# A state-space and feed-forward block: the convolution's last tap written three columns further left, its tail copies gathered, its steps spread anew

## The chip, the core and the metric

The kernel runs on one core of one Trainium2 chip. The metric is the device time of one execution in microseconds (us). A profiled execution has a span, from its first to its last instruction, and its own time, which is a little longer.

Five queues work side by side and meet through semaphores: TensorE (PE in the rows; its weight loads are PEld), VectorE (DVE), ScalarE (ACT), GpSimd (POOL) and SyncE (SP), which here only issues DMAs. Each takes its instructions strictly in the order in which they are written.

## The reference, cut to what matters

```python
x_proj, z = jnp.split(x @ W_in + b_in, 2, axis=-1)          # x: 8 x 1024 x 512, E = 1024
xc = conv1d(x_proj, conv_w, causal, 4 taps per channel) + conv_b
def step(h, xt):
    h = jnp.tanh(xt @ A + h)                                  # 16 states
    return h, h @ C.T + Dp * xt
y = jax.nn.sigmoid(z) * scan(step, h0, xc)
x = layernorm(x + y @ W_out + b_out)
n = layernorm(x) * gamma + beta
x = layernorm(x + 0.5 * (silu(n @ w1 + b1) @ w2 + b2))        # w1, w2 dequantised, groups of 128
```

The convolution needs, for each of the 1024 channels, the three values that came before the current stretch of time. They are the tail of the stretch before.

## The kernel before, in words

Time is cut into 16 chunks of 64 positions; a chunk of all 8 sequences is 512 tokens. Channels lie on the 128 partitions, so the 1024 channels of the projection are eight tiles of 128x512, and the 512 model channels are four. The loop runs in 19 rounds. In round r, chunk f = r is projected, convolved and scanned, chunk m = r - 1 is gated and projected back, chunk b = r - 2 passes the feed-forward part, and chunk d = r - 3 gets its last layer norm. All four are present in rounds 3 to 15; round 2 lacks only d; rounds 0 and 1 have no feed-forward work; from round 16 on there is no f and so no convolution.

A round has two parts. In the **projection phase** TensorE computes the eight tiles of `x_proj` (twelve matmuls each), with the transposes for chunks d and b between them. After it come 18 **steps**, s = 0 to 17. In a step TensorE runs four fc1 products of step s and four fc2 products of step s - 2, two matmuls each, and among them twelve matmuls of a tile of z (odd steps) or of the output projection (even steps from 4 on); an odd step up to 13 ends with one more matmul, `ch`. The products write to three PSUM banks of `work` in rotation, so each waits until the reader of the product three before it is done. The reader of an fc1 product is VectorE (`fc1_group`, L769) for three of four, and of an fc2 product VectorE (`fc2_add`, L789) for two of four in steps 3 to 13; ScalarE has the others (L481, L510). At the end of step 8 stands `u_proj` (L1105), which needs the whole convolution of chunk f and starts the scan.

The convolution lies on VectorE. `xp` holds, for each tile and sequence, three columns of tail (0 to 2) and 64 columns of projection. `conv_step(c, pair, j, i)` is one instruction on tile e = 2·pair + i. With four pairs of tiles and five values of j there are 20 double steps, 40 instructions a chunk: j = 0 starts the accumulator (L704), j = 1 and 2 add a tap each (L709), j = 3 copies the tile's last three columns to columns 0 to 2 for the next chunk (L713), and j = 4 adds the last tap and writes the result over the 64 columns (L715). Afterwards `u_proj` and ScalarE's `xc_copy` read the result there.

Two tables set where these lie. `CONV_B` = 11 double steps go to the projection phase, in three pieces between the small vector work of `body`; `CONV_A` sends the other 18 instructions to steps 4 to 8, spread over the four places i = 0 to 3 of a step. In the projection phase VectorE also makes `nT_lo` (L760), the low parts of the feed-forward input: ScalarE's `nT_evac` of the third and fourth piece waits for the first and second `nT_lo`, and the first fc1 products of step 0 wait for all of them. In rounds 0 and 1 VectorE also splits weights (L681, L683).

Of the kernel before, what the change touches and what calls it, by code (L numbers as in the profile page):

```python
# [42 lines left out]
T = 64  # L43
# [29 lines left out]
CONV_A = {4: 4, 5: 4, 6: 4, 7: 4, 8: 2}  # L73
# [23 lines left out]
def conv_in_a(s, i):  # L97

    a, n = 2 * CONV_B + sum(CONV_A.get(q, 0) for q in range(s)), CONV_A.get(s, 0)
    return [(q // 10, q // 2 % 5, q % 2) for q in range(a + (n * i + 3) // 4, a + (n * (i + 1) + 3) // 4)]  # L100
# [55 lines left out]
def seq_block_kernel(nc, xT_d, x_d, win_d, wout_d, q1_d, q2_d, par_d, bout_d, b2_d, a_d, ct_d,  # L156
                     selu_d, selh_d, ident_d, out_d):
    ctx = ExitStack()
    with ctx:
# [3 lines left out]
        def sem(name):  # L163
            return ctx.enter_context(nc.semaphore(name))
# [71 lines left out]
        s_conv = sem("conv_step")  # L236
        s_xc = sem("x_conv_copied")
# [190 lines left out]
        def _(act):  # L428
# [7 lines left out]
            def xp_evac(c, e):  # L436
                act.wait_ge(s_xp_ps, nth(c, 8, e + 1))
                if ran(c - 1):
                    act.wait_ge(s_xc, nth(c - 1, 8, e + 1))
                nc.scalar.activation(xp[:, e, :, PAD:PAD + T], heads(work[XP_BANK[e]][:, :]), ACT.Identity,  # L440
                                     bias=col(COL_BIN + e), scale=1.0 / W_SCALE).then_inc(s_xp, 1)

            def xc_copy(c, e):
                act.wait_ge(s_conv, nth(c, 5 * KE, 10 * (e // 2) + 9 + e % 2))
                if ran(c - 1):
                    act.wait_ge(s_v, nth(c - 1, 8, e + 1))
                nc.scalar.activation(xc[:, e, :, :], xp[:, e, :, PAD:PAD + T], ACT.Copy).then_inc(s_xc, 1)
# [201 lines left out]
        def _(dve):  # L649
# [41 lines left out]
            def conv_step(c, pair, j, i):  # L691


                per, at = 5 * KE, 10 * pair
# [13 lines left out]
                if j < KC - 1:  # L708
                    nc.vector.scalar_tensor_tensor(acc, x[:, :, j:j + T], col(COL_CW + KC * e + j), acc,  # L709
                                                   ALU.mult, ALU.add).then_inc(s_conv, 1)  # L710
                elif j == KC - 1:

                    nc.vector.tensor_copy(x[:, :, 0:PAD], x[:, :, T:T + PAD]).then_inc(s_conv, 1)  # L713
                else:
                    nc.vector.scalar_tensor_tensor(x[:, :, PAD:PAD + T], x[:, :, PAD:PAD + T],  # L715
                                                   col(COL_CW + KC * e + PAD), acc,
                                                   ALU.mult, ALU.add).then_inc(s_conv, 1)

# [105 lines left out]
            def conv_b(R, a, z):  # L824
                if R.has_f:
                    for n in range(a, z):
                        for i in range(2):
                            conv_step(R.f, n // 5, n % 5, i)

            def body(R):  # L830

                if R.has_b:
                    for t in range(TT):
                        residual(R.b, t)
                        ln_stats(R.b, 0, xr, s_r, t)
                    ln_finish(R.b, 0)
                conv_b(R, 0, 1)
# [7 lines left out]
                if R.has_b:  # L845
                    for k in range(2):
                        nT_lo(R.b, k)
                conv_b(R, 9, CONV_B)
# [8 lines left out]
                for s in range(STEPS):  # L857
# [4 lines left out]
                    for i in range(KD):  # L862
# [13 lines left out]
                        if R.has_f:  # L876
                            for pair, j, tile in conv_in_a(s, i):
                                conv_step(R.f, pair, j, tile)
                        if R.has_m and s % 2 == 0 and GATE_POOL <= s // 2 < KE:
# [103 lines left out]
        def _(pe):  # L983
# [111 lines left out]
            def u_proj(R):  # L1095
# [3 lines left out]
                pe.wait_ge(s_conv, nth(R.f, 5 * KE, 5 * KE))  # L1099
# [3 lines left out]
                for e in range(KE):  # L1103
                    q = 32 * (e % 4)
                    mm = nc.tensor.matmul(bank(R.f, "u", 0)[q:q + 32, :], a_sb[:, e, :], xp[:, e, :, PAD:PAD + T],  # L1105
# [205 lines left out]
```

## Time and profile before

| | |
|---|---|
| median of 3 runs | 2296.9 us (2295.44 to 2297.74) |
| profiled execution: own time | 2297.38 us |
| profiled execution: span | 2295.6 us |
| TensorE busy | 2125.9 us, 93% |
| VectorE busy | 1845.3 us, 80% |
| ScalarE busy | 1618.0 us, 70% |
| GpSimd busy | 1244.5 us, 54% |
| chain that ended last | TensorE 70%, VectorE 13%, issue 10%, ScalarE 5% |
| one round with all parts (start of `u_proj` to start of the next) | 136.8 us |

A matmul of 512 columns is shown with about 380 ns, but the next starts about 216 ns after it, so the starts tell how fast TensorE goes and a gap between starts of more than 216 ns is lost time. Shares of the whole span mix stages with different limits; the stages of a round are to be read apart.

### The profile page before, as it was taken

Reading aid. Unit: us, or ns where it says so; the run is one execution under the profiler, and the core shown is the slowest. Engines: PE = TensorE matmul, PEld = TensorE weight load, DVE = VectorE, ACT = ScalarE, POOL = GpSimd, SP = SyncE. Lnnn points to the kernel's source line nnn. Section 1 sums busy time; section 2 is a strip of 40 time slices with the busy share of each in tenths; the row PEclk is TensorE's granted clock in tenths of the full one; section 3 lists DMA queues with packets and bytes.
Section 4 is the critical chain, followed back from the end, with each engine's and each line's share of the span. In section 5 each row is a group of like instructions: output and inputs, shape, how many; then the busy total and the mean of one; then the engine's idle time right before and its main releaser. Section 6 shows DMA issues by size and latency. Waiting matters only on the chain.

```text
span 2295.6 us, 32183 instructions
## 1 busy us (share of the span) xinstructions
PE 2125.9 (93%) x10112; PEld 933.6 (41%) x10112; DVE 1845.3 (80%) x2882; ACT 1618.0 (70%) x3217; POOL 1244.5 (54%) x975
## 2 busy tenths in 40 slices
PE   5879999999999999999999999999999999997977
PEld 2334443434444343444434444343444434343432
DVE  6568788897878889787887978889787888976777
ACT  2556777768677676777768777676867768676656
POOL 0335636466463655646466463646636375564746
PEclk8899999999999999999999999999999999998989
DMA  4310000001010000101000000000101000000100
GB/s 156 134 59 1 29 10 37 19 19 37 1 47 10 28 28 19 38 1 47 10 28 29 19 28 10 28 29 19 38 1 47 10 28 29 19 19 1 38 2 36
DMA packets 14825, 68.15 MB, mean 30 GB/s; under 512 B 1936, under 2 KB 2576, under 8 KB 9408
## 3 DMA queue, kind: packets, MB, share of 16 engines
q1 hardware_dynamic: 14656, 66.10, 8.1%
q8 instruction: 81, 1.33, 0.2%
q14 instruction: 88, 0.72, 0.1%
HBM read 49.32 MB, written 16.78 MB: 29 GB/s over the span
## 4 chain that ended last, share of the span: by engine, by line
PE 70%; DVE 13%; issue 10%; ACT 5%; POOL 1%; DMA 1%; DVEq 0%; ACTq 0%; POOLq 0%; SPq 0%
PE work L986 8%; PE work L987 8%; PE work L988 8%; PE work L1083 8%; PE work L1071 7%; PE work L1072 7%; PE work L1084 7%; DVE ffn_tmp L769 4%; PE acc L988 4%; PE acc L986 4%; PE acc L987 4%; DVE conv_acc L709 3%; DVE zT L789 2%; PE work L1105 1%; PE work L1117 1%
## 5 line engine op out<-in xcount | busy, mean ns | idle before, releaser
L769 DVE SCALAR_TENSOR_TENSOR ffn_tmp<-work,par,ffn_tmp 128x512 f32<-128x512 f32 x768 | 572.2, 745 | 147.9 <-PE work L1072 121.6
L924 POOL TENSOR_TENSOR zT<-zT,tmp 128x512 f32<-128x512 f32 x416 | 541.4, 1310 | 219.9 <-ACT tmp L510 216.4
L917 POOL TENSOR_TENSOR f_ring<-ffn_tmp,f_ring 128x512 f16<-128x512 f32 x256 | 314.1, 1227 | 462.5 <-ACT f_ring L495 462.4
L789 DVE SCALAR_TENSOR_TENSOR zT<-work,par,zT 128x512 f32<-128x512 f32 x544 | 403.8, 743 | 147.4 <-PE work L1084 147.3
L510 ACT ACTIVATE tmp<-work,par 128x512 f32<-128x512 f32 x416 | 284.0, 683 | 281.7 <-PE work L1084 281.3
L1083 PE MATMUL work<-f_ring,q 128*128 128x512 f16 x1024 | 390.4, 381 | 55.1 <-DVE ffn_tmp L769 41.1
L986 PE MATMUL work<-xT_ring,win 128*128 128x512 f16 x1024 | 393.3, 384 | 40.2 <-DVE xT_ring L688 19.9
L1071 PE MATMUL work<-nT,q 128*128 128x512 f16 x1024 | 391.5, 382 | 22.1 <-ACT zT L503 8.0
L987 PE MATMUL work<-xT_ring,win 128*128 128x512 f16 x1024 | 392.5, 383 | 0.0
L988 PE MATMUL work<-xT_ring,win 128*128 128x512 f16 x1024 | 392.1, 383 | 0.0
L1072 PE MATMUL work<-nT,q 128*128 128x512 f16 x1024 | 390.4, 381 | 0.0
L1084 PE MATMUL work<-f_ring,q 128*128 128x512 f16 x1024 | 388.0, 379 | 0.0
L537 ACT ACTIVATE h_sb<-h_sb,u_sb 128x1 f32<-128x1 f32 x1024 | 299.7, 293 | 27.8
L709 DVE SCALAR_TENSOR_TENSOR conv_acc<-xp,par,conv_acc 128x512 f32<-128x512 f32 x256 | 241.5, 978 | 0.0
L934 POOL TENSOR_TENSOR y_ring<-gy,y_ring 128x512 f16<-128x512 f32 x128 | 149.6, 1169 | 166.1 <-DVE y_ring L822 166.1
L481 ACT ACTIVATE ffn_tmp<-work,par 128x512 f32<-128x512 f32 x256 | 198.0, 774 | 57.1 <-PE work L1072 55.6
L1083 PEld LDWEIGHTS work<-f_ring,q 128*128 128x128 f16 x1024 | 99.4, 97 | 283.2 <-DVE ffn_tmp L769 107.7
L986 PE MATMUL acc<-wout,y_ring 128*128 128x512 f16 x512 | 194.0, 379 | 0.7 <-POOL y_ring L934 0.7
L988 PE MATMUL acc<-wout,y_ring 128*128 128x512 f16 x512 | 194.0, 379 | 0.0
L987 PE MATMUL acc<-wout,y_ring 128*128 128x512 f16 x512 | 194.0, 379 | 0.0
L1071 PEld LDWEIGHTS work<-nT,q 128*128 128x128 f16 x1024 | 100.3, 98 | 191.2 <-DVE ffn_tmp L769 26.8
L986 PEld LDWEIGHTS work<-xT_ring,win 128*128 128x128 f16 x1024 | 101.7, 99 | 183.4 <-issue 41.9
(87 smaller groups left out, 2897.2 us busy)
## 6 DMA issues: line engine op xcount, KB each, us to landing
conv_acc<-xT_dram SPq DMA_DIRECT2D x32, 512.0 KB, 3.7
xr<-x_dram SPq DMA_DIRECT2D x16, 1024.0 KB, 4.9
out_dram<-x1b SPq DMA_DIRECT2D x15, 1024.0 KB, 3.8
x1b<-q_dram SPq DMA_DIRECT2D x4, 1024.0 KB, 4.8
ffn_tmp<-q_dram SPq DMA_DIRECT2D x4, 1024.0 KB, 4.9
x1b<-win_dram SPq DMA_DIRECT2D x2, 1024.0 KB, 8.1
ffn_tmp<-win_dram SPq DMA_DIRECT2D x2, 1024.0 KB, 6.4
x1b<-wout_dram SPq DMA_DIRECT2D x1, 1024.0 KB, 4.8
```

The lines of the kernel that those rows point to most:

```text
L709: nc.vector.scalar_tensor_tensor(acc, x[:, :, j:j + T], col(COL_CW + KC * e + j), acc, ALU.mult, ALU.add).then_inc(s_conv, 1)
L769: nc.vector.scalar_tensor_tensor(fa[:, s % 2, :], bank(c, "fc1", (s, g))[:, :], col(COL_S1 + KD * s + g), fa[:, s % 2, :], ALU.mult, ALU.a ...
L789: nc.vector.scalar_tensor_tensor(zT[:, m, :], src[:, :], scale, zT[:, m, :], ALU.mult, ALU.add).then_inc(s_zd, 1)
L917: nc.gpsimd.tensor_tensor(f_ring[:, s % 3, 1, :], fs[:, s % 2, :], f_ring[:, s % 3, 0, :], ALU.subtract).then_inc(s_flo, 1)
L924: nc.gpsimd.tensor_tensor(zT[:, m, :], zT[:, m, :], tmp[:, m - 2, :], ALU.add).then_inc(s_zp, 1)
L986: nc.tensor.matmul(out, lhs_hi, rhs_hi, start=start, stop=False)
L987: nc.tensor.matmul(out, lhs_hi, rhs_lo, start=False, stop=False)
L988: return nc.tensor.matmul(out, lhs_lo, rhs_hi, start=False, stop=stop)
L1071: nc.tensor.matmul(out, w, nT[:, 0, g, :], start=True, stop=False)
L1072: nc.tensor.matmul(out, w, nT[:, 1, g, :], start=False, stop=True).then_inc(s_p1, 1)
L1083: nc.tensor.matmul(out, w, f_ring[:, k % 3, 0, :], start=True, stop=False)
L1084: nc.tensor.matmul(out, w, f_ring[:, k % 3, 1, :], start=False, stop=True).then_inc(s_p2, 1)
```

## The change

The last tap no longer writes over its own input columns. It reads columns 3 to 66 and writes columns 0 to 63. So the tail (columns 64 to 66) is still there afterwards, the old tail in columns 0 to 2 is gone once the last tap has read past it, and the copy of the tail for the next chunk can come later. The double step j = 3 that copied falls away: 16 double steps are left, 32 instructions a chunk. `u_proj` and `xc_copy` read columns 0 to 63.

The tail copies become `keep_tail`, one instruction for four tiles, twice a chunk: the first half at the end of step 10, the second in the next round's projection phase, ahead of the convolution. Each waits until `u_proj` and `xc_copy` have read the result. ScalarE's `xp_evac` gets one more wait, for the half that holds its tile.

`CONV_B` stays 11, but its eleven double steps are all taps now. `CONV_A` sends two instructions to each of steps 4 to 8, at places i = 0 and i = 2. The pieces of `nT_lo` move: one after the ninth double step, one after the tenth, two after the eleventh.

```diff
-CONV_A = {4: 4, 5: 4, 6: 4, 7: 4, 8: 2}
+CONV_A = {4: 2, 5: 2, 6: 2, 7: 2, 8: 2}
+STEP_PAD = 10
...
-    return [(q // 10, q // 2 % 5, q % 2) for q in range(a + (n * i + 3) // 4, a + (n * (i + 1) + 3) // 4)]
+    return [(q // 8, q // 2 % 4, q % 2) for q in range(a + (n * i + 3) // 4, a + (n * (i + 1) + 3) // 4)]
...
                     act.wait_ge(s_xc, nth(c - 1, 8, e + 1))
+                    act.wait_ge(s_pad, nth(c - 1, 2, 1 + e // (KE // 2)))
...
-                nc.scalar.activation(xc[:, e, :, :], xp[:, e, :, PAD:PAD + T], ACT.Copy).then_inc(s_xc, 1)
+                nc.scalar.activation(xc[:, e, :, :], xp[:, e, :, 0:T], ACT.Copy).then_inc(s_xc, 1)
...
-                elif j == KC - 1:
-
-                    nc.vector.tensor_copy(x[:, :, 0:PAD], x[:, :, T:T + PAD]).then_inc(s_conv, 1)
                 else:
-                    nc.vector.scalar_tensor_tensor(x[:, :, PAD:PAD + T], x[:, :, PAD:PAD + T],
+
+                    nc.vector.scalar_tensor_tensor(x[:, :, 0:T], x[:, :, PAD:PAD + T],
                                                    col(COL_CW + KC * e + PAD), acc,
                                                    ALU.mult, ALU.add).then_inc(s_conv, 1)
+
+            def keep_tail(c, half):
+
+                e = slice(half * KE // 2, (half + 1) * KE // 2)
+                dve.wait_ge(s_u_ps, nth(c, 1, 1))
+                dve.wait_ge(s_xc, nth(c, 8, (half + 1) * KE // 2))
+                nc.vector.tensor_copy(xp[:, e, :, 0:PAD], xp[:, e, :, T:T + PAD]).then_inc(s_pad, 1)
...
+                if R.has_f and R.has_m:
+                    keep_tail(R.m, 1)
                 conv_b(R, 0, 1)
...
-                    for k in range(2):
-                        nT_lo(R.b, k)
-                conv_b(R, 9, CONV_B)
+                    nT_lo(R.b, 0)
+                conv_b(R, 9, 10)
+                if R.has_b:
+                    nT_lo(R.b, 1)
+                conv_b(R, 10, CONV_B)
...
+                        if R.has_f and R.has_next and s == STEP_PAD and i == 3:
+                            keep_tail(R.f, 0)
...
-                    mm = nc.tensor.matmul(bank(R.f, "u", 0)[q:q + 32, :], a_sb[:, e, :], xp[:, e, :, PAD:PAD + T],
+                    mm = nc.tensor.matmul(bank(R.f, "u", 0)[q:q + 32, :], a_sb[:, e, :], xp[:, e, :, 0:T],
```

VectorE in the projection phase of a round that has all parts, before; `conv_acc` and `xp` are the convolution, `nT<-tmp,nT` is `nT_lo`, `h_hi` and `h_lo` are the parts of the scan's states:

```order
L713 COPY xp<-xp 128x8x3 x2
L796 CAST h_hi<-h_sb 128x64
L798 TENSOR_TENSOR h_lo<-h_sb,h_hi 128x64
L715 SCALAR_TENSOR_TENSOR xp<-xp,par,conv_acc 128x8x64 x2
L704 TENSOR_SCALAR conv_acc<-xp,par 128x512 x2
L709 SCALAR_TENSOR_TENSOR conv_acc<-xp,par,conv_acc 128x512 x4
L713 COPY xp<-xp 128x8x3 x2
L760 TENSOR_TENSOR nT<-tmp,nT 128x512 x2
L715 SCALAR_TENSOR_TENSOR xp<-xp,par,conv_acc 128x8x64 x2
L704 TENSOR_SCALAR conv_acc<-xp,par 128x512 x2
L760 TENSOR_TENSOR nT<-tmp,nT 128x512 x2
```

The same stretch of VectorE now, where L707, L712, L716 and L768 are what L704, L709, L715 and L760 were:

```order
L716 SCALAR_TENSOR_TENSOR xp<-xp,par,conv_acc 128x8x64 x2
L804 CAST h_hi<-h_sb 128x64
L806 TENSOR_TENSOR h_lo<-h_sb,h_hi 128x64
L707 TENSOR_SCALAR conv_acc<-xp,par 128x512 x2
L712 SCALAR_TENSOR_TENSOR conv_acc<-xp,par,conv_acc 128x512 x4
L716 SCALAR_TENSOR_TENSOR xp<-xp,par,conv_acc 128x8x64 x2
L707 TENSOR_SCALAR conv_acc<-xp,par 128x512 x2
L768 TENSOR_TENSOR nT<-tmp,nT 128x512
L712 SCALAR_TENSOR_TENSOR conv_acc<-xp,par,conv_acc 128x512 x2
L768 TENSOR_TENSOR nT<-tmp,nT 128x512
L712 SCALAR_TENSOR_TENSOR conv_acc<-xp,par,conv_acc 128x512 x2
L768 TENSOR_TENSOR nT<-tmp,nT 128x512 x2
```

Here two more taps of each of two pairs stand ahead of the end of the phase, the two pairs of copies are gone, and the four `nT_lo` are divided one, one and two.

VectorE in step 4 before, with the PSUM buffer of each read (`work0` to `work2`); the row `nmr` is the shift of a layer norm that ends the step:

```order
L789 SCALAR_TENSOR_TENSOR zT<-work1,par,zT 128x512
L709 SCALAR_TENSOR_TENSOR conv_acc<-xp,par,conv_acc 128x512
L769 SCALAR_TENSOR_TENSOR ffn_tmp<-work2,par,ffn_tmp 128x512
L789 SCALAR_TENSOR_TENSOR zT<-work0,par,zT 128x512
L709 SCALAR_TENSOR_TENSOR conv_acc<-xp,par,conv_acc 128x512
L769 SCALAR_TENSOR_TENSOR ffn_tmp<-work1,par,ffn_tmp 128x512
L709 SCALAR_TENSOR_TENSOR conv_acc<-xp,par,conv_acc 128x512
L769 SCALAR_TENSOR_TENSOR ffn_tmp<-work0,par,ffn_tmp 128x512
L709 SCALAR_TENSOR_TENSOR conv_acc<-xp,par,conv_acc 128x512
L741 SCALAR_TENSOR_TENSOR nmr<-mv,rstd 128x4
```

The same step of VectorE now:

```order
L797 SCALAR_TENSOR_TENSOR zT<-work1,par,zT 128x512
L716 SCALAR_TENSOR_TENSOR xp<-xp,par,conv_acc 128x8x64
L777 SCALAR_TENSOR_TENSOR ffn_tmp<-work2,par,ffn_tmp 128x512
L797 SCALAR_TENSOR_TENSOR zT<-work0,par,zT 128x512
L777 SCALAR_TENSOR_TENSOR ffn_tmp<-work1,par,ffn_tmp 128x512
L716 SCALAR_TENSOR_TENSOR xp<-xp,par,conv_acc 128x8x64
L777 SCALAR_TENSOR_TENSOR ffn_tmp<-work0,par,ffn_tmp 128x512
L749 SCALAR_TENSOR_TENSOR nmr<-mv,rstd 128x4
```

Two of the four convolution instructions are gone from between the PSUM reads; those at places i = 1 and i = 3 are the ones that left.

## Rows read from the trace of the kernel before

**Rows 1.** Stretches: length; busy PE, PEld, DVE, ACT, POOL (x count); clock; DMA share, GB/s.

```profile
1250.20:1274.90 24.70, 24.02 (x140) 12.83 (x139) 20.82 (x45) 19.11 (x42) 5.81 (x4) 1.00 0.01 1
...
1295.30:1332.00 36.70, 32.95 (x148) 12.79 (x148) 36.27 (x53) 23.62 (x38) 27.77 (x21) 1.00 0.07 29
1332.00:1387.10 55.10, 54.58 (x266) 24.43 (x266) 39.82 (x58) 44.88 (x100) 36.04 (x30) 1.00 0.12 39
```

**Rows 2.** TensorE's timeline of one round: start, us, instruction, [idle before <-releaser].

```profile
1251.92 0.38 PE L986 MATMUL work<-xT_ring,win 128*128 128x512 f16 x1 [0.68 <-DVE xT_ring L688]
...
1265.30 0.38 PE L988 MATMUL work<-xT_ring,win 128*128 128x512 f16 x1
...
1295.36 0.38 PE L986 MATMUL acc<-wout,y_ring 128*128 128x512 f16 x1
...
1302.31 0.39 PE L1083 MATMUL work<-f_ring,q 128*128 128x512 f16 x1 [0.87 <-DVE ffn_tmp L769]
...
1325.51 0.38 PE L986 MATMUL acc<-wout,y_ring 128*128 128x512 f16 x1
...
1331.96 1.93 PE L1105 MATMUL work<-xp,a_sb 128*32 128x512 f32 x16
```

**Rows 3.** Convolution instructions of steps 4 to 8: line, form, count, busy us, mean ns.

```profile
L709 DVE SCALAR_TENSOR_TENSOR conv_acc<-xp,par,conv_acc 128x512 f32<-128x512 f32 x8 | 9.8, 1220 | 0.0
...
L715 DVE SCALAR_TENSOR_TENSOR xp<-xp,par,conv_acc 128x512 f32<-128x512 f32 x4 | 3.7, 931 | 0.0
...
L704 DVE TENSOR_SCALAR conv_acc<-xp,par 128x512 f32<-128x512 f32 x2 | 1.8, 912 | 0.0
L713 DVE COPY xp<-xp 128x24 f32<-128x24 f32 x4 | 1.7, 435 | 0.0
```

**Rows 4.** VectorE's timeline in steps 4 and 5: two taps, and one's successor.

```profile
1300.28 1.31 DVE L709 SCALAR_TENSOR_TENSOR conv_acc<-xp,par,conv_acc 128x512 f32<-128x512 f32 x1
...
1309.79 0.73 DVE L715 SCALAR_TENSOR_TENSOR xp<-xp,par,conv_acc 128x512 f32<-128x512 f32 x1
1310.45 0.74 DVE L769 SCALAR_TENSOR_TENSOR ffn_tmp<-work,par,ffn_tmp 128x512 f32<-128x512 f32 x1
```

**Rows 5.** GpSimd's timeline at the same two places.

```profile
1299.89 1.15 POOL L917 TENSOR_TENSOR f_ring<-ffn_tmp,f_ring 128x512 f16<-128x512 f32 x1
...
1309.93 3.41 POOL L924 TENSOR_TENSOR zT<-zT,tmp 128x512 f32<-128x512 f32 x2 [2.16 <-ACT tmp L510]
```

**Rows 6.** VectorE's timeline in the projection phase.

```profile
1259.61 0.24 DVE L741 SCALAR_TENSOR_TENSOR nmr<-mv,rstd 128x4 f32<-128x4 f32 x2 [1.08 <-POOL rstd L907]
...
1267.87 0.29 DVE L713 COPY xp<-xp 128x24 f32<-128x24 f32 x2
1270.11 0.69 DVE L760 TENSOR_TENSOR nT<-tmp,nT 128x512 f16<-128x512 f32 x1 [1.94 <-ACT tmp L473]
...
1274.29 1.45 DVE L760 TENSOR_TENSOR nT<-tmp,nT 128x512 f16<-128x512 f32 x2
```

**Rows 7.** ScalarE's timeline there: evacuation of tile 5, fourth `nT_evac`.

```profile
1266.79 0.68 ACT L440 ACTIVATE xp<-work,par 128x512 f32<-128x512 f32 x1
...
1273.56 0.78 ACT L471 ACTIVATE nT<-work,par 128x512 f16<-128x512 f32 x1
```

**Rows 8.** VectorE's timeline in the steps of round 1.

```profile
106.38 7.07 DVE L709 SCALAR_TENSOR_TENSOR conv_acc<-xp,par,conv_acc 128x512 f32<-128x512 f32 x4
113.37 1.94 DVE L713 COPY xp<-xp 128x24 f32<-128x24 f32 x2
...
126.80 0.29 DVE L713 COPY xp<-xp 128x24 f32<-128x24 f32 x2
```

**Rows 9.** TensorE's timeline in round 1.

```profile
91.33 0.21 PE L1127 MATMUL work<-h_hi,selh 128*48 128x64 f16 x1 [1.15 <-DVE h_lo L798]
...
119.38 0.38 PE L988 MATMUL acc<-wout,y_ring 128*128 128x512 f16 x1
129.21 3.64 PE L1105 MATMUL work<-xp,a_sb 128*32 128x512 f32 x16 [9.45 <-DVE xp L715]
```

More of the change, by code:

```diff
@@ L236, in seq_block_kernel @@
         s_conv = sem("conv_step")
+        s_pad = sem("conv_tail_kept")
         s_xc = sem("x_conv_copied")
@@ L443, in xc_copy @@
             def xc_copy(c, e):
-                act.wait_ge(s_conv, nth(c, 5 * KE, 10 * (e // 2) + 9 + e % 2))
+                act.wait_ge(s_conv, nth(c, 4 * KE, 8 * (e // 2) + 7 + e % 2))
                 if ran(c - 1):
                     act.wait_ge(s_v, nth(c - 1, 8, e + 1))
-                nc.scalar.activation(xc[:, e, :, :], xp[:, e, :, PAD:PAD + T], ACT.Copy).then_inc(s_xc, 1)
+                nc.scalar.activation(xc[:, e, :, :], xp[:, e, :, 0:T], ACT.Copy).then_inc(s_xc, 1)
             def ln_apply(c, n, t, dst, src, done):
@@ L691, in conv_step @@
             def conv_step(c, pair, j, i):
-                per, at = 5 * KE, 10 * pair
+                per, at = 4 * KE, 8 * pair
                 e = 2 * pair + i
@@ L827, in conv_b @@
                         for i in range(2):
-                            conv_step(R.f, n // 5, n % 5, i)
+                            conv_step(R.f, n // 4, n % 4, i)
             def body(R):
@@ L1098, in u_proj @@
                     pe.wait_ge(s_const, 16 * 7)
-                pe.wait_ge(s_conv, nth(R.f, 5 * KE, 5 * KE))
+                pe.wait_ge(s_conv, nth(R.f, 4 * KE, 4 * KE))
                 before = bank_before(R, "u", 0)
```

## The prediction

> **What bounds the kernel now.** I read the busy time by stretch first, for one round that has all parts; the other such rounds repeat it to a few hundredths of a us. Steps 9 to 17 (the stretch 1332.00 to 1387.10) hold TensorE busy for 54.58 of 55.10 us: TensorE sets the pace. In the projection phase (1250.20 to 1274.90) it is busy for 24.02 of 24.70. In steps 4 to 8 (1295.30 to 1332.00) it has only 32.95 of 36.70, while VectorE is busy for 36.27 [rows 1]. There VectorE is the bound.
>
> TensorE's timeline says how much that costs. The 63 matmuls from 1251.92 to 1265.30 start 62 intervals apart, so one takes 13.38 / 62 = 0.216 us when nothing waits. Steps 4 to 8 have 3 x 28 + 2 x 29 = 142 matmuls, which is 30.64 us; from the first at 1295.36 to `u_proj` at 1331.96 there are 36.60 us [rows 2]. So **5.96 us a round are lost** in these five steps. The largest loss is the wait of 0.87 at 1302.31 for VectorE's `fc1_group` (L769) [rows 2], which had a convolution tap ahead of it in the queue: with three PSUM banks in rotation, a reader that comes late holds the next product but two.
>
> Next the forms of VectorE in that stretch. Fourteen taps (L709, L715, L704) and four tail copies (L713) take 9.8 + 3.7 + 1.8 + 1.7 = 17.0 us [rows 3]. A tap has two prices. The one at 1300.28 takes 1.31 us [rows 4] and began while a GpSimd operation ran from 1299.89 to 1301.04; the one at 1309.79 takes 0.73 and found GpSimd idle for 2.16 us, until 1309.93 [rows 5]. Its successor starts at 1310.45, so it holds the queue for 0.66 [rows 4]. The projection phase has little GpSimd work (5.81 us [rows 1], all of it at the start), so taps are cheap there.
>
> **The change part by part, steps 4 to 8.** Four taps and four copies leave. The ten taps that stay are the last tap of pair 2 (two L715) and all of pair 3 (two L704, four L709, two L715). So four L709 at 1.22 and four copies at 0.435 go [rows 3]; each overlaps its successor by 0.07, as above, which makes 4 x 1.15 + 4 x 0.365 = 6.06 us. VectorE's 36.27 become 30.2, just under TensorE's 30.64: TensorE becomes the bound again, with a VectorE that is nearly full and must be on time.
>
> What remains lost is read from step 8, which had two instructions, at i = 0 and i = 2, already before. It took 1331.96 - 1325.51 = 6.45 us [rows 2] for 28 matmuls, 6.05: 0.40 lost, of which a part came over from the overloaded step 7. Five steps like it lose 2.0 us at most; I take 0.28 a step, 1.4 in all. **Gain 4.5 us a round.** Bounds: if the steps become as smooth as 9 to 17, which lose 0.52 in their whole stretch [rows 1], the gain is 5.96 - 0.5 = 5.5. If every remaining tap is as dear as the one at 1300.28, it holds the queue for 1.24; ten cost 12.4 where the mixture above costs 2 x 0.84 + 4 x 1.15 + 4 x 0.86 = 9.7, VectorE needs 30.2 + 2.7 = 32.9 and sets the pace again: 36.3 - 32.9 = 3.4.
>
> The Trainium skill's page "SBUF — State Buffer" (section "Who interferes with whom") says that a VectorE instruction with two SBUF inputs shares a port pair with a GpSimd instruction that reads SBUF, that whoever starts first holds it, and that the other waits in full. Rows 4 and 5 agree (1.31 beside GpSimd, 0.73 alone). If every remaining tap met such an operation, the time would be that of rival (a), 2247; by the mixture of the rows it is the forecast.
>
> Shorter steps make the remaining taps dearer: GpSimd's 27.77 us [rows 1] fill 76% of 36.7 us but 87% of 32. Scaling the part above 0.66 of a tap by 87/76 adds 10 x 0.31 x 0.14 = 0.4 us to VectorE, within the bounds; it is a reason not to take less than 1.4 for what remains lost.
>
> **Projection phase.** Eleven double steps become 22 taps where there were 18 taps and four copies. Ahead of the first `nT_lo` stand 18 taps where 14 taps and four copies did: plus 4 x 0.66, minus two pairs of copies at about 0.2 (the last at 1267.87, 0.29 for two, overlapping), so 2.2 us. They are covered: VectorE waited 1.94 us before the first `nT_lo` at 1270.11 [rows 6], and part of the added pair is a start of pair 2 at 0.5 a tap rather than 0.66. By the queue's order I get 1269.9 to 1270.4 for it. Its inputs are in time: tile 5 is evacuated from 1266.79 on [rows 7], and the tap that reads it comes after 1269. From 1270.8 a pair of taps takes 1.3, so the second `nT_lo` ends at 1272.8, 0.7 later than now and still ahead of the fourth `nT_evac` at 1273.56 [rows 7], which needs it. Another pair takes 1.3, to 1274.1, and the last two `nT_lo` can start as now, at 1274.29 [rows 6]. Cost on TensorE: nothing. Without that cover it would be up to 2.2 us a round.
>
> `keep_tail` is priced by the nearest row, a copy of 24 elements at about 0.1 us of queue alone (0.29 for two with their overlap) [rows 6] and 0.435 beside GpSimd [rows 3]; with 96 elements I take 0.2, with 1.3 (a whole GpSimd operation) as the upper end. The one in the projection phase lies ahead of a wait of 1.08 us for GpSimd's rstd at 1259.61 [rows 6]; the one in step 10 in a stretch where VectorE is busy for 39.82 of 55.10 us [rows 1]. Nothing for both. Their waits (`u_proj`, `xc_copy` of the tiles) end in the same queue order at step 8 and step 16, long before; behind them would stand the convolution and `y_hi`. ScalarE's new wait is for a copy at about 1257.5 where the tile's evacuation comes after 1262: nothing. The last tap's shifted write stays one instruction on the same tile with the same count, so its row is kept (L715), neither gain nor loss.
>
> **Rounds 0 and 1** have no feed-forward work. In round 0 only the last pair's copies lie ahead of `u_proj`: 0.2 us. In round 1 VectorE runs the second part of the convolution without a gap up to `u_proj`, for which TensorE, done at 119.6, waits 9.45 us until 129.21 [rows 9]. Four L709 (7.07), two copies (1.94) and two more (0.29) leave that chain [rows 8]: 9.3 us. In exchange 4 x 0.66 = 2.65 us of taps enter the projection phase, where `h_lo` behind them is waited for at 91.33 [rows 9], so they lie on the path. Net 6.65, and TensorE then arrives at 119.6 + 2.65 = 122.3, so the wait is nearly gone. `u_proj` itself took 3.64 after that wait and takes 1.93 in a steady round [rows 2, 9]; I add 1.3 for it and take **8 us**. Bounds: 2 if the removed instructions were worth only their undisturbed 4 x 0.66 + 2.2, and 10.
>
> **Sum.** Rounds 2 to 15, fourteen of them, have convolution and feed-forward together: 14 x 4.5 = 63. With 8 and 0.2: 71. The profiled execution took 2297.4 us (span 2295.6, 1.8 around it); its median is 0.5 lower. 2297.4 - 71 = 2226.
>
> **Rivals.** (a) VectorE stays the bound in steps 4 to 8, because each remaining tap meets a GpSimd operation as the one at 1300.28 did: 3.4 a round and 3 in round 1, 2297.4 - 50.6 = 2247. For it: VectorE's 30.2 against 30.64 leaves no room. Against: step 8. (b) The steps become smooth: 14 x 5.5 + 10 = 87, 2210. Against it: the tap at i = 0 still stands ahead of the first `fc1_group`. (c) Slower: the added taps delay the last `nT_lo` and the first fc1 products wait. TensorE loses from the point where VectorE is more than 0.7 us late there and the sum turns at about 5.2 us. That would need the 22 taps at the price of steps 4 to 8, 0.4 dearer each, 9 us late: 8.5 lost, 4 more than gained, 14 x 4 = 56 slower, 2345 with round 1. Against it: GpSimd has nothing to do there after its rstd. (d) The loss is not VectorE's queue and another wait takes its place (ScalarE's `fc1_first`, busy for 23.62 of 36.70 [rows 1], whose reads stand behind its own silu work): only round 1 gains, 2289 to 2295; within 0.2% (4.6 us, about what a measurement can tell) only if round 1 fails too.
>
> **How the numbers follow.** Forecast (3.9 to 5.1 a round) 0.62, (a) 0.18, (b) 0.12, (c) 0.04, (d) 0.04, of which half within 0.2%. Faster: 0.62 + 0.18 + 0.12 + 0.02 = 0.94; same 0.02; slower 0.04. The range runs from (b) to a little above (a), 2210 to 2248, which leaves out (c), (d) and the tails of (a) and (b).
>
> **What would show it.** Right: steps 4 to 8 of a round in about 32 us from the first output-projection matmul to `u_proj`, a round of 132.3 instead of 136.8, VectorE no longer busy without a break there, the first `nT_lo` still waiting for ScalarE or just in time, and fc1 of step 0 as early after the projection as before. In round 1 `u_proj` at about 122.5. Wrong: VectorE full through steps 4 to 8 at a mean tap above 1.2 (a), or idle time of TensorE at the start of step 0 put down to `nT` (c), or waits for ScalarE in steps 4 to 8 (d).

## The result, and the profile after

| | before | after |
|---|---|---|
| median, on the same chip | 2296.2 us (2293.2 to 2297.7) | 2242.0 us (2241.1 to 2242.9) |
| ratio | 1 | 0.9765 (0.9749 to 0.9782) |
| span of the profiled execution | 2295.6 us | 2240.8 us |
| one round with all parts, `u_proj` to `u_proj` | 136.75 us | 133.0 us |
| VectorE busy | 1845.3 us | 1787.0 us |
| share of VectorE in the chain that ended last | 13% | 8% |

The change makes the kernel faster by 54 us; 71 were forecast. The answer to [rows 1] first: busy time by stretch, after, for the projection phase, steps 4 to 8 and steps 9 to 17 of one round (columns as there).

```profile
1218.90:1243.60 24.70, 24.02 (x140) 12.84 (x139) 23.14 (x46) 19.12 (x42) 5.56 (x4) 1.00 0.00 1
1263.80:1297.00 33.20, 31.83 (x144) 13.48 (x142) 30.21 (x45) 23.50 (x38) 27.29 (x21) 1.00 0.08 33
1297.10:1352.00 54.90, 54.43 (x265) 24.31 (x266) 39.73 (x59) 44.77 (x100) 35.96 (x30) 1.00 0.12 39
```

The projection phase has 2.3 us more of VectorE work and TensorE's 24.02 us are unchanged. In steps 4 to 8 VectorE went from 36.27 to 30.21 us and is no longer full, yet TensorE is still not busy throughout. TensorE's timeline there, after, answers to [rows 2]:

```profile
1264.04 0.38 PE L1000 MATMUL acc<-wout,y_ring 128*128 128x512 f16 x1
...
1274.96 0.39 PE L1097 MATMUL work<-f_ring,q 128*128 128x512 f16 x1 [0.29 <-DVE ffn_tmp L777]
...
1288.32 0.39 PE L1097 MATMUL work<-f_ring,q 128*128 128x512 f16 x1 [0.56 <-DVE ffn_tmp L777]
...
1294.97 0.39 PE L1097 MATMUL work<-f_ring,q 128*128 128x512 f16 x1 [0.23 <-DVE ffn_tmp L777]
...
1297.02 1.93 PE L1119 MATMUL work<-xp,a_sb 128*32 128x512 f32 x16
```

From 1264.04 to `u_proj` there are 32.98 us for the same 142 matmuls, 30.64 us: **2.3 us a round are still lost**, where 5.96 were lost before and 1.4 forecast. By the gaps between starts the losses of steps 4 to 8 are 0.31, 0.46, 0.31, 0.72 and 0.38, one in each step, always at the first fc2 matmul of place i = 2 (L1097), which waits for `fc1_group(1)` (L777). That reader stands right behind the tap at i = 0 in VectorE's queue.

The forms of VectorE in this stretch, after, against [rows 3] (line, form, count, busy us, mean ns, idle before and its releaser):

```profile
L797 DVE SCALAR_TENSOR_TENSOR zT<-work,par,zT 128x512 f32<-128x512 f32 x10 | 7.4, 741 | 2.7 <-PE work L1098 2.7
L712 DVE SCALAR_TENSOR_TENSOR conv_acc<-xp,par,conv_acc 128x512 f32<-128x512 f32 x4 | 4.5, 1127 | 0.0
L716 DVE SCALAR_TENSOR_TENSOR xp<-xp,par,conv_acc 128x512 f32<-128x512 f32 x4 | 3.9, 983 | 0.0
...
L707 DVE TENSOR_SCALAR conv_acc<-xp,par 128x512 f32<-128x512 f32 x2 | 2.0, 996 | 0.0
```

Ten taps take 10.4 us, 1.04 each, and VectorE now idles 2.7 us, waiting for TensorE. But the mean hides a pattern. VectorE's timeline of step 5, after, with the first tap of step 6, and GpSimd's at the same places:

```profile
1272.78 1.46 DVE L707 TENSOR_SCALAR conv_acc<-xp,par 128x512 f32<-128x512 f32 x1
1274.16 0.74 DVE L777 SCALAR_TENSOR_TENSOR ffn_tmp<-work,par,ffn_tmp 128x512 f32<-128x512 f32 x1
...
1276.14 0.53 DVE L707 TENSOR_SCALAR conv_acc<-xp,par 128x512 f32<-128x512 f32 x1
...
1279.51 1.31 DVE L712 SCALAR_TENSOR_TENSOR conv_acc<-xp,par,conv_acc 128x512 f32<-128x512 f32 x1
```

```profile
1272.69 1.26 POOL L944 TENSOR_TENSOR gy<-gth,gy 128x512 f32<-128x512 f32 x1
...
1279.10 1.17 POOL L948 TENSOR_TENSOR y_ring<-gy,y_ring 128x512 f16<-128x512 f32 x1
```

The tap at i = 0 starts at 1272.78, 0.09 behind GpSimd's gate product, and takes 1.46 us; the one at i = 2 takes 0.53. It is so in all five steps of this round: the taps at i = 0 take 1.07, 1.46, 1.31, 1.73 and 1.39 us, those at i = 2 0.74, 0.53, 0.73, 0.73 and 0.74. Each time the dear one begins beside GpSimd's gate (L944), 0.1 us after it in odd steps, or `y_lo` (L948), 0.3 to 0.6 us after it in even steps. What it pays is the rest of that operation: the tap at 1279.51 ends at 1280.82, 0.55 us after `y_lo` does (1280.27). Each of the 52 two-input taps of rounds 3 to 15 that began with at least 0.5 us of a GpSimd operation left ends 0.55 us behind that operation, whether 0.51 or 1.18 us of it remained.

VectorE in the projection phase, after, against [rows 6]:

```profile
1226.21 0.21 DVE L725 COPY xp<-xp 128x96 f32<-128x96 f32 x1
...
1228.06 0.23 DVE L749 SCALAR_TENSOR_TENSOR nmr<-mv,rstd 128x4 f32<-128x4 f32 x2 [0.74 <-POOL rstd L921]
...
1238.79 0.69 DVE L768 TENSOR_TENSOR nT<-tmp,nT 128x512 f16<-128x512 f32 x1 [0.35 <-ACT tmp L476]
...
1243.73 0.69 DVE L768 TENSOR_TENSOR nT<-tmp,nT 128x512 f16<-128x512 f32 x1 [0.40 <-ACT tmp L476]
```

`keep_tail` takes 0.21 us ahead of a wait that is left at 0.74. The first and the last `nT_lo` still wait for ScalarE. TensorE runs from the projection into fc1 of step 0 without a gap, as before; the fourth product waits 0.25 us for ScalarE's read of the first, as before.

Round 1 is the other surprise. VectorE, GpSimd and TensorE there, after, against [rows 8, 9]:

```profile
109.16 3.11 DVE L716 SCALAR_TENSOR_TENSOR xp<-xp,par,conv_acc 128x512 f32<-128x512 f32 x2
112.19 3.51 DVE L707 TENSOR_SCALAR conv_acc<-xp,par 128x512 f32<-128x512 f32 x2
...
116.29 7.24 DVE L712 SCALAR_TENSOR_TENSOR conv_acc<-xp,par,conv_acc 128x512 f32<-128x512 f32 x4
...
124.11 3.27 DVE L716 SCALAR_TENSOR_TENSOR xp<-xp,par,conv_acc 128x512 f32<-128x512 f32 x2
```

```profile
118.99 2.33 POOL L959 TENSOR_SCALAR q<-x1b 128x2048 f16<-128x2048 int32 x1
...
121.29 1.69 POOL L944 TENSOR_TENSOR gy<-gth,gy 128x512 f32<-128x512 f32 x1
122.95 2.33 POOL L959 TENSOR_SCALAR q<-ffn_tmp 128x2048 f16<-128x2048 int32 x1
```

```profile
93.72 0.25 PE L1141 MATMUL work<-h_hi,selh 128*48 128x64 f16 x1 [5.17 <-DVE h_lo L806]
...
127.44 3.22 PE L1119 MATMUL work<-xp,a_sb 128*32 128x512 f32 x16 [5.14 <-DVE xp L716]
```

`u_proj` starts at 127.44 where it started at 129.21; about 122.5 was forecast. GpSimd works there without a break from 105.92 to 126.83, and all ten taps of round 1's steps begin beside one of its operations: five beside a conversion of the feed-forward weights (L959), five beside the gate product or `y_lo`. They take 17.1 us, 1.7 each.

### The profile page after: what moved, and what is told of

Read it like the earlier page. It is cut to its first block, busy times and chain, and to the rows that moved or that the text cites. A ratio compares the mean times of both kernels' runs of the same rounds, so it can differ in the third digit from the quotient of the medians.

```text
span 2240.8 us, 32115 instructions
## 1 busy us (share of the span) xinstructions
PE 2104.5 (94%) x10112; PEld 940.7 (42%) x10112; DVE 1787.0 (80%) x2784; ACT 1616.3 (72%) x3217; POOL 1233.1 (55%) x975
## 4 chain that ended last, share of the span: by engine, by line
PE 74%; issue 9%; DVE 8%; ACT 6%; POOL 1%; DMA 1%; DVEq 0%; ACTq 0%; POOLq 0%; SPq 0%
PE work L1097 9%; PE work L1000 8%; PE work L1001 8%; PE work L1002 8%; PE work L1098 8%; PE work L1085 8%; PE work L1086 7%; PE acc L1002 4%; PE acc L1000 4%; PE acc L1001 4%; DVE ffn_tmp L777 3%; PE work L1119 1%; DVE zT L797 1%; PE work L1131 1%; PE acc L1033 1%
## 5 line engine op out<-in xcount | busy, mean ns | idle before, releaser
L777 DVE SCALAR_TENSOR_TENSOR ffn_tmp<-work,par,ffn_tmp 128x512 f32<-128x512 f32 x768 | 572.2, 745 | 148.2 <-PE work L1086 121.3
L1097 PE MATMUL work<-f_ring,q 128*128 128x512 f16 x1024 | 390.1, 381 | 30.3 <-DVE ffn_tmp L777 15.6
L948 POOL TENSOR_TENSOR y_ring<-gy,y_ring 128x512 f16<-128x512 f32 x128 | 150.1, 1173 | 163.0 <-DVE y_ring L830 163.0
L712 DVE SCALAR_TENSOR_TENSOR conv_acc<-xp,par,conv_acc 128x512 f32<-128x512 f32 x256 | 205.2, 845 | 0.0
L1097 PEld LDWEIGHTS work<-f_ring,q 128*128 128x128 f16 x1024 | 99.5, 97 | 232.4 <-DVE ffn_tmp L777 69.1
```

The lines of the kernel that those rows point to most:

```text
L777: nc.vector.scalar_tensor_tensor(fa[:, s % 2, :], bank(c, "fc1", (s, g))[:, :], col(COL_S1 + KD * s + g), fa[:, s % 2, :], ALU.mult, ALU.a ...
L1097: nc.tensor.matmul(out, w, f_ring[:, k % 3, 0, :], start=True, stop=False)
```

## The experiments

The theory after the result: what counts is not how much vector work lies in steps 4 to 8, but whether a tap starts while GpSimd works and stands ahead of a reader that TensorE needs soon. The runs take the change apart first, and then test this. All rounds below are `u_proj` to `u_proj` in the steady rounds.

**The copies alone.** The four tail copies a round leave steps 4 to 8, the four taps stay there. All four `nT_lo` follow the ninth double step.

```
-CONV_B = 11
-CONV_A = {4: 2, 5: 2, 6: 2, 7: 2, 8: 2}
+CONV_B = 9
+CONV_A = {4: 3, 5: 3, 6: 3, 7: 3, 8: 2}
...
```

> One part of the change alone: the shifted last tap and the gathered tail copies, while the projection phase keeps its 18 taps (nine double steps) and steps 4 to 8 keep their 14 (3, 3, 3, 3, 2 a step). Theory (what TensorE loses is the VectorE queue ahead of its PSUM readers): four copies of 0.365 us of queue leave, 1.5 of the 5.96 us lost a round; 14 x 1.5 plus 2 in round 1 makes 2296 - 23 = 2273 us. Rival (the copies cost little, since two of the four take 0.08 us of queue and fall where nothing waits): under 0.8 a round, 2285 us or more.

Measured: 2288.4 us, ratio 0.9971 (0.9962 to 0.9981), a round of 136.3. The rival held: removing the copies alone is worth 0.5 us a round, a third of the 1.46 that the forecast counted for them. TensorE still loses 5.54 us in steps 4 to 8 (36.18 us from the first output-projection matmul to `u_proj`, less 30.64). TensorE, VectorE and GpSimd at one of the gaps:

```profile
1311.43 0.38 PE L1091 MATMUL work<-f_ring,q 128*128 128x512 f16 x1 [0.76 <-DVE ffn_tmp L777]
```

```profile
1308.86 1.77 DVE L712 SCALAR_TENSOR_TENSOR conv_acc<-xp,par,conv_acc 128x512 f32<-128x512 f32 x1
1310.55 0.74 DVE L777 SCALAR_TENSOR_TENSOR ffn_tmp<-work,par,ffn_tmp 128x512 f32<-128x512 f32 x1
```

```profile
1308.82 1.26 POOL L932 TENSOR_TENSOR zT<-zT,tmp 128x512 f32<-128x512 f32 x1 [0.82 <-ACT tmp L513]
```

The tap that starts 0.04 us behind a GpSimd operation takes 1.77 us, and TensorE waits 0.76 for the reader behind it.

**The taps alone.** The kernel before, with four more taps a round in the projection phase and all copies kept; the four `nT_lo` are divided one, one and two, as in the change.

```
-CONV_B = 11
-CONV_A = {4: 4, 5: 4, 6: 4, 7: 4, 8: 2}
+CONV_B = 13
+CONV_A = {4: 3, 5: 3, 6: 3, 7: 3, 8: 2}
...
```

> The other part alone, on the kernel before: tail copies stay per tile, but 13 of its 20 double steps (22 taps and four copies) lie in the projection phase and 14 instructions (ten taps, four copies; 3, 3, 3, 3, 2 a step) in steps 4 to 8. Theory (queue): four taps of 1.15 leave steps 4 to 8; with the copies still in the queue some 3.2 us a round are lost there, 2.8 gained; 14 x 2.8 plus 1 in round 1: 2256 us. Rival (the sum of VectorE's work decides, 4.6 less than 36.3 is near TensorE's 30.6): 4.5 a round, 2232 us. If the phase's cover does not hold with the copies left in, the gain is below 2 a round, 2268 us or more.

Measured: 2259.9 us, ratio 0.9852 (0.9837 to 0.9867), a round of 134.2. The theory held. The taps bring 2.5 us a round, the copies 0.5, both together 3.7: the two together bring more than their sum. In both partial runs steps 4 to 7 have their three instructions at places i = 0 to 2, which is neither the order before nor the one after, so the two prices are not of the copies and the taps alone. TensorE's loss in steps 4 to 8 is 3.48 us (34.12 less 30.64), 2.48 less than before, so the whole gain of the round lies there and the projection phase took the added taps in this form too.

**The same taps at other places.** The changed kernel, with the two taps of steps 4 to 7 at i = 2 and 3 where they stood at 0 and 2.

```
+PLACES = {4: (2, 3), 5: (2, 3), 6: (2, 3), 7: (2, 3), 8: (0, 2)}
...
-    return [(q // 8, q // 2 % 4, q % 2) for q in range(a + (n * i + 3) // 4, a + (n * (i + 1) + 3) // 4)]
+    at = PLACES[s].index(i) if n and i in PLACES[s] else n
+    return [(q // 8, q // 2 % 4, q % 2) for q in range(a + at, a + min(at + 1, n))]
```

> The changed kernel with the two taps of steps 4 to 7 at places i = 2 and 3 in place of 0 and 2; step 8 stays at 0 and 2. Theory (a tap at i = 0 starts while GpSimd is at work, takes 1.1 to 1.7 us, and stands ahead of the fc1 reader that TensorE needs next): losses of 0.30, 0.46, 0.30 and 0.71 us in steps 4 to 7 fall to 0.1 or 0.2 each; 1.1 us a round less, 2242 - 15 = 2227 us. Rival (what counts is how much work VectorE has in the five steps, not where): 2242 us within 2.

Measured: 2220.1 us, ratio 0.9675 (0.9661 to 0.969), a round of 131.4. Not one instruction was removed or added, and some 22 us went. The loss in steps 4 to 8 fell from 2.3 to 0.65 us, and 0.55 of that is one gap, in step 8, where the tap at i = 0 was left. TensorE, VectorE and GpSimd there:

```profile
1280.21 0.39 PE L1099 MATMUL work<-f_ring,q 128*128 128x512 f16 x1 [0.39 <-DVE ffn_tmp L779]
```

```profile
1277.94 1.55 DVE L718 SCALAR_TENSOR_TENSOR xp<-xp,par,conv_acc 128x512 f32<-128x512 f32 x1
```

```profile
1277.79 1.15 POOL L950 TENSOR_TENSOR y_ring<-gy,y_ring 128x512 f16<-128x512 f32 x1
```

The reader behind a tap counts as well: the four taps at i = 3, the last place of a step, meet GpSimd too and take 0.99, 0.77, 1.02 and 0.91 us, yet TensorE loses nothing in those steps. The tap at i = 0 of step 4 took 1.07 us in the changed kernel and cost 0.31.

**Twelve double steps in the projection phase.** Step 8's two taps go behind the last `nT_lo`.

```
-CONV_B = 11
-CONV_A = {4: 2, 5: 2, 6: 2, 7: 2, 8: 2}
+CONV_B = 12
+CONV_A = {4: 2, 5: 2, 6: 2, 7: 2}
...
```

> The changed kernel with a twelfth double step in the projection phase, behind the last nT_lo, and none in step 8. Theory (the last vector work of the phase has 0.69 us of idle time behind it before the first fc1 reader, and that reader is not yet waited for): step 8 loses nothing (0.40 and 0.09 us go), step 0 nothing new; 0.45 a round less and 1 to 2 in round 1, 2234 us. Rival (the cover of the phase is used up: 1.33 us more stand ahead of the first fc1 reader and TensorE waits for it at step 0 or 1): 0.6 lost against 0.45 gained, 2242 to 2246 us.

Measured: 2238.7 us, ratio 0.9758 (0.9743 to 0.9772), between the two and by the interval no different from the changed kernel. The loss in steps 4 to 8 fell by only 0.4 us, to 1.92: step 8's 0.38 and step 4's 0.31 went, but steps 5 and 6 rose from 0.46 and 0.31 to 0.63 and 0.39. Steps 0 to 3 take 0.19 us longer, as the rival said in kind, and a round is 132.9. Alone this edit decides nothing.

**Place or GpSimd?** The run with the taps at i = 2 and 3 moved them away from i = 0 and from GpSimd's gate at once. Here they stay, and the two GpSimd operations that they met shrink.

```
-                nc.gpsimd.tensor_tensor(gy[:, e % 2, :], gth[:, :], gy[:, e % 2, :], ALU.mult).then_inc(s_yp, 1)
+                nc.gpsimd.tensor_tensor(gy[:, e % 2, 0:1], gth[:, 0:1], gy[:, e % 2, 0:1], ALU.mult).then_inc(s_yp, 1)
...
-                nc.gpsimd.tensor_tensor(y_ring[:, e % 3, 1, :], gy[:, e % 2, :], y_ring[:, e % 3, 0, :],
+                nc.gpsimd.tensor_tensor(y_ring[:, e % 3, 1, 0:1], gy[:, e % 2, 0:1], y_ring[:, e % 3, 0, 0:1],
...
```

> The changed kernel, but GpSimd's gate product and its y_lo difference, the two operations that the tap at place i = 0 met in every step, are done on one column of 512 (so the gate and the low half of y are left undone but for a column, and the output is not the reference's). No tap is moved. Theory (the tap at i = 0 is dear because GpSimd is reading, and a tap of 0.7 us at that place would cost TensorE little): the taps at i = 0 in steps 4 to 8 fall from 1.39 us to 0.7 to 0.9, what TensorE loses there falls from 2.26 us to 0.3 to 0.9 a round, the round from 133.05 to about 131.5, the time to about 2220 us. Rival (the place alone decides: any tap ahead of fc1_group(1) makes TensorE wait): the loss stays at 1.8 us or more and the time at 2235 us or above.

Measured: 2209.7 us, ratio 0.963 (0.9615 to 0.9644), a round of 131.1. The theory held, and went further than it said. VectorE's tap at i = 0 in step 6, GpSimd's `y_lo` just ahead of it, and steps 4 to 8 by stretch:

```profile
1257.73 0.74 DVE L712 SCALAR_TENSOR_TENSOR conv_acc<-xp,par,conv_acc 128x512 f32<-128x512 f32 x1
```

```profile
1257.32 0.19 POOL L948 TENSOR_TENSOR y_ring<-gy,y_ring 128x1 f16<-128x1 f32 x1
```

```profile
1243.00:1273.80 30.80, 30.80 (x146) 13.73 (x144) 27.12 (x45) 23.17 (x38) 19.93 (x21) 1.00 0.08 35
```

All ten taps take 0.54 or 0.74 to 0.75 us, TensorE is busy for every one of these 30.80 us, and the only gap left is the 0.09 at `u_proj`. A tap at i = 0 does no harm by itself. About 9 of the 32 us came from rounds 1 and 2 (4.5 each), where the lighter gate helps too: in round 1 five of the ten taps had met these two operations.

**Places 1 and 2.** `PLACES` as above, but (1, 2) in each of steps 4 to 8.

> The changed kernel with the two taps of each of steps 4 to 8 at places i = 1 and 2. Theory (what hurts is a tap that meets a GpSimd operation ahead of a read of fc1's bank, wherever it stands): at i = 1 the tap starts about when GpSimd starts the low half of silu, 1.16 to 1.33 us long, so it takes 1.2 to 1.6 us and stands ahead of fc1_group(2); TensorE still loses 1.5 to 2.5 us a round and the time is 2235 to 2246 us. Rival (only place i = 0 is bad, since fc1_group(1) is the read that TensorE needs soonest): the loss is below 0.8 us and the time is about 2221 us.

Measured: 2248.8 us, ratio 0.9802 (0.9786 to 0.9819), a round of 133.4: the theory, and a little worse than its range. TensorE loses 2.7 us in steps 4 to 8, but not evenly. TensorE, VectorE (a tap each from steps 4, 5 and 7) and GpSimd (step 4):

```profile
1273.43 0.39 PE L1099 MATMUL work<-f_ring,q 128*128 128x512 f16 x1 [0.74 <-DVE ffn_tmp L779]
```

```profile
1271.04 1.68 DVE L718 SCALAR_TENSOR_TENSOR xp<-xp,par,conv_acc 128x512 f32<-128x512 f32 x1
...
1278.23 0.54 DVE L709 TENSOR_SCALAR conv_acc<-xp,par 128x512 f32<-128x512 f32 x1
...
1291.71 0.74 DVE L714 SCALAR_TENSOR_TENSOR conv_acc<-xp,par,conv_acc 128x512 f32<-128x512 f32 x1
```

```profile
1271.01 1.16 POOL L933 TENSOR_TENSOR f_ring<-ffn_tmp,f_ring 128x512 f16<-128x512 f32 x1
```

Steps 4 and 6, whose taps took 1.68 and 1.09, 1.28 and 1.50, lose 1.13 and 1.16 us. Steps 5 and 7, whose taps found GpSimd idle or within 0.25 us of the end of its operation (0.54 twice, 0.74 and 0.75), lose nothing, at the same places. Step 8 loses the remaining 0.4.

**Both edits.** Taps of steps 4 to 7 at i = 2 and 3, those of step 8 behind the last `nT_lo`.

> Two of the earlier edits in one: the taps of steps 4 to 7 stand at places i = 2 and 3, and the two taps of step 8 are done in the projection phase, behind the last nT_lo, so that step 8 has none. Theory (the 0.65 us that steps 4 to 8 still lost with the taps at 2 and 3 came from step 8's tap at i = 0 beside GpSimd, 1.55 us; the twelfth double step behind the last nT_lo costs the projection phase nothing): steps 4 to 8 lose about 0.1 us a round, the round falls from 131.37 to about 130.8 us, the time to about 2213 us. Rival (the projection phase is full with eleven double steps, and the twelfth comes back as a wait of fc1 at step 0): the round stays at 131.3 us or more and the time at 2220 us or above.

Measured: **2213.9 us, ratio 0.9646 (0.9632 to 0.9661)**, a round of 131.1: the whole computation, 28 us faster than the changed kernel and 80 than the one before. The stretch from step 4 to `u_proj`:

```profile
1248.10:1278.80 30.70, 30.70 (x143) 13.78 (x141) 27.22 (x44) 23.27 (x38) 25.39 (x21) 1.00 0.08 35
```

TensorE has no gap there but the 0.09 at `u_proj`, and VectorE is busy for 27.22 us. The projection phase had room for most of the twelfth double step, not for all of it: fc1 of step 0 is not later, but VectorE's queue is 0.6 us later in step 1, where the third fc1 product now waits 0.18 us for it, and steps 0 to 3 take 20.63 us for 20.44. So the round came to 131.1 and not to the 130.8 of the theory; the rival's wait is there, at 0.2 us.

**Round 1's conversions.** GpSimd converts one column of each weight piece; the rest is filled with a constant at the start.

```
+                dst, raw = (dst[:, 0:1], raw[:, 0:1]) if kind == "q1" else (dst[:, :, 0:1], raw[:, :, 0:1])
                 nc.gpsimd.tensor_scalar(dst, raw, -128.0, 1.0, ALU.add, ALU.mult).then_inc(s_wq, 1)
...
+            nc.gpsimd.memset(q1[:, :, :], -16.0).then_inc(s_pool0, 1)
+            nc.gpsimd.memset(q2[:, :, :], -16.0).then_inc(s_pool0, 1)
```

> The changed kernel, but GpSimd converts one column of each piece of fc1's and fc2's weights in round 1 (the rest of the two weight arrays is filled with a constant at the start, so those weights are left unconverted and the output is not the reference's). Theory (round 1 gained 2 us where 8 were forecast because the conversions, 2.33 us each on GpSimd, lay beside all ten taps of its steps and made each 1.7 us): the ten taps fall to 0.7 to 0.9 us each, round 1's projection into u starts 5 to 6 us earlier, near 122 us where it was 127.4, and the whole kernel takes about 2236 us. Rival (round 1 waits for ScalarE's or the weights' own arrival, not for the taps): that projection still starts after 126 us and the time stays within 2 us of the changed kernel's.

Measured: 2242.5 us, ratio 0.9763 (0.9741 to 0.9784): as a whole no gain, which is what the rival said. But `u_proj` of round 0 starts at 49.09 us instead of 42.44, and that of round 1 80.16 us behind it instead of 85.0. The fill itself had held VectorE up (last section), so the time decides nothing, and the fill was moved:

```
+                if R.first:
+                    pool.wait_ge(s_pad, 1)
+                    for w in (q1, q2):
...
+                            nc.gpsimd.memset(w[:, 2 * z:2 * z + 2, :].bitcast(F32) if w is q1 else w[:, KF // 2 * z:KF // 2 * (z + 1), :].bitcast(F32), 0.0).then_inc(s_pool0, 1)
```

> The earlier run with light weight conversions, but with the fill of the two weight arrays (zeros here) moved from the kernel's start, where it held VectorE back by 6.65 us, into a stretch of round 0 in which VectorE is idle; again only one column of each piece is converted, so the weights are left out but for that. Theory (what round 1 missed is the cost of its taps beside the conversions): round 0's projection into u starts at 42.4 as in the changed kernel, round 1's 80 to 81 us behind it (85.0 in the changed kernel), round 2's about 103.7 behind that, and the whole kernel takes 2235 to 2237 us. Rival (the 4.8 us that the earlier run showed between rounds 0 and 1 only took back what its late start had lost): the distance is 84 us or more and the time 2240 us or more.

Measured: 2237.5 us, ratio 0.9743 (0.9727 to 0.976). By the time alone it lies at the edge: 4.5 us below the changed kernel, half a microsecond above the theory's range, and its interval overlaps the changed kernel's. The distances in the trace decide for the theory: `u_proj` of round 0 at 43.19, of round 1 79.67 us later (80 to 81 expected, 84 or more by the rival), of round 2 103.79 later. VectorE's ten taps of round 1, and `u_proj`:

```profile
110.11 1.62 DVE L716 SCALAR_TENSOR_TENSOR xp<-xp,par,conv_acc 128x512 f32<-128x512 f32 x2
111.65 1.94 DVE L707 TENSOR_SCALAR conv_acc<-xp,par 128x512 f32<-128x512 f32 x2
...
115.70 2.73 DVE L712 SCALAR_TENSOR_TENSOR conv_acc<-xp,par,conv_acc 128x512 f32<-128x512 f32 x4
...
121.10 1.41 DVE L716 SCALAR_TENSOR_TENSOR xp<-xp,par,conv_acc 128x512 f32<-128x512 f32 x2
```

```profile
122.86 1.92 PE L1129 MATMUL work<-xp,a_sb 128*32 128x512 f32 x16
```

7.7 us for the ten instead of 17.1, and `u_proj` starts at 122.86 without a wait. Of the 6.9 us that rounds 1 and 2 gain in the trace, 2.4 are lost again in rounds 3 to 15, each 0.2 longer, 1.4 behind the last `u_proj` and 0.7 ahead of the first; why stays open.

The conversions are not the whole cause. In the run with the light gate they stay, and `u_proj` of round 1 starts 80.5 us behind that of round 0 all the same (85.0 in the changed kernel). What made the taps dear was that GpSimd worked without a break; lightening either part of its work gives most of the loss back.

## Why the prediction was right in sign and 16 us short

By the traces, the span fell by 54.8 us. Up to `u_proj` of round 0: 0.5 (0.2 forecast). Round 1: 1.3 (8 forecast). Rounds 2 to 15: 51.8, or 3.7 each (14 x 4.5 = 63 forecast). After the last `u_proj`: 1.2 (none forecast). The time lies inside the range.

**What held.** Steps 4 to 8 were VectorE's, and its excess of work was what TensorE waited for: with four taps and four copies gone VectorE's busy time there fell by 6.06 us (36.27 to 30.21), the sum made, and it now waits for TensorE. That the figures agree to the last digit is luck: which taps are dear changed, and only their mean stayed. Rival (a), a VectorE that stays full, fell with that, though 3.7 a round is nearer to its 3.4 than to 4.5 and below the forecast's own 3.9 to 5.1: its price was about right and its mechanism wrong, as five of the ten taps met a GpSimd operation and not all. The cover in the projection phase held at each point that was named: the first `nT_lo` still waits, 0.35 us; the last two come as ScalarE allows; fc1 of step 0 is not later. So rival (c) fell (in its sum 9 us less the 0.7 of cover are 8.3 and not 8.5, on which nothing hangs), and the twelfth double step shows that room for nearly two more taps was left even then: they cost 0.2. `keep_tail` took 0.21 where 0.2 was assumed, and hid. Rival (d) fell: the waits left in steps 4 to 8 are for VectorE. The smooth case (b) did not come about, but the run with a light gate and the one with both edits reached its price, 131.1 a round against 136.8 less 5.5: "the tap at i = 0 still stands ahead of the first `fc1_group`", its counterargument, named the right place.

**The first term that failed: "I take 0.28 a step, 1.4 in all"**. It measured 0.46 a step, 2.3 in all, and those 0.9 are the 0.8 us a round that is missing, 11 us in all. Even the 2.0 "at most" was no bound. The 0.28 came from step 8 before, with a discount for what an overloaded step 7 handed on; and the cost of the taps was a mixture of cheap and dear ones. The mean came out as in that mixture (1.04 us). But the dear ones did not fall anywhere: at this spacing of the steps GpSimd's gate or `y_lo` starts just ahead of the tap at i = 0 in every step, so all five dear taps stand ahead of `fc1_group(1)`, and all five cheap ones at i = 2, where nobody was late. Step 8 before was no model for all five: its tap at i = 0 met `y_lo` and took 1.16 us, where those of steps 5 and 7 now start 0.1 us behind the gate product and take 1.46 and 1.73. Two runs show it from two sides: the same taps at i = 2 and 3 lose nothing in steps 4 to 7, and the same taps at i = 0 without GpSimd's work lose nothing.

The Trainium skill's page "SBUF — State Buffer", section "Who interferes with whom", was weighed in the prediction as a price per tap; the rows agree with it again (the tap of step 6 at i = 0 took 1.31 us, begun 0.41 behind `y_lo`, the one at i = 2 0.73). What its rule asks for here is more: since whoever comes first holds the ports, one must ask which start meets which, step by step, and who stands behind the loser.

**The second: round 1's "net 6.65 … I take 8 us"**. It measured 1.3. The sum took the removed instructions at their price before, 9.3 us, and left the others as they were. Before, 14 taps and the copies met GpSimd's work, and the last four taps and two copies ran after GpSimd was done, at 125.00; after, the ten that stay lie wholly beside that work, the conversions and the gate, and take 1.7 each, 17.1 us. The price of the removed taps was waiting for GpSimd's operations, and these stayed. Nor did the 1.3 added for `u_proj` itself come: behind a wait of 5.14 us it took 3.22, where it had taken 3.64. The part that enters the projection phase was right in kind: `h_lo` is 2.4 us later (93.72 for 91.33), 2.65 forecast. The lower bound, 2, was itself too high.

**The copies** were counted as a fixed 4 x 0.365 us. Alone they bring 0.5 a round, with the taps gone 1.2 (3.7 against the taps' 2.5). A reason that fits, not shown apart from the places of the taps: while a reader is late by a dear tap anyway, an instruction less in the queue brings little.

What stays open: 1.7 us a round that TensorE loses in steps 0 to 3 in the changed kernel, 1.9 in the one with both edits; the largest single gap, 0.7 us, is put down to ScalarE's reads of the first fc2 products. No run tried it.

## What to carry to other kernels

When an engine's queue is nearly full but no longer the bound, ask not for its total but, instruction by instruction, what each one meets when it starts and which reader stands behind it; in loops with a fixed beat a meeting happens in every pass or in none, so a mean price is the wrong term. Try the same work at other places of the step before removing work: here that was worth 22 us for no instruction less. And when part of a chain is removed, price what stays anew: it may slide wholly under a neighbour that it met only in part.

## What was not expected of the hardware

A GpSimd operation that only writes held VectorE to its end. GpSimd's and VectorE's timelines at the start of the run that filled the weights at its start, and then VectorE's of the changed kernel without that fill:

```profile
2.11 6.93 POOL L992 MEMSET q<- 128x8192 f16 x1
8.97 6.96 POOL L993 MEMSET q<- 128x8192 f16 x1
```

```profile
2.87 6.20 DVE L655 TENSOR_SCALAR par<-par 128x8 f32<-128x8 f32 x1 [2.87 <-DMA par<-par_dram]
...
8.97 8.05 DVE L684 TENSOR_SCALAR win<-x1b 128x2048 f16<-128x2048 f32 x1
```

```profile
2.79 0.17 DVE L655 TENSOR_SCALAR par<-par 128x8 f32<-128x8 f32 x1 [2.79 <-DMA par<-par_dram]
...
9.43 1.23 DVE L684 TENSOR_SCALAR win<-x1b 128x2048 f16<-128x2048 f32 x1 [1.93 <-DMA x1b<-win_dram]
```

An instruction of 8 columns took 6.20 us and ended at 9.07, when the first fill did (9.04); the next large one took 8.05 instead of 1.23 and ended 1.09 after the second fill. Both have one input, so it is not the case of two inputs from before. The Trainium skill's same section says that VectorE's `tensor_scalar` can enter a mode that uses the port pair it shares with GpSimd, and that the one that comes later is then blocked in full; these rows agree. The same mode would explain why `TENSOR_SCALAR` taps (L707), 0.53 us alone, rose to 1.46 like the two-input ones; that is not shown apart.

Nor does every GpSimd operation hold VectorE. In the run with the light gate, `rstd` on 128x4 values ran from 1245.17 for 1.02 us; the two-input tap that began beside it at 1245.67 took 0.74, as alone.
